# A two-layer graph network on one core: layer 0 replanned, the nodes' half product moved into it, the division put into an addition

### What does this kernel compute?

```python
# layer 0: row = src, col = dst
agg = segment_sum(x[col], row)                    # gathered rows, summed by src
deg = segment_sum(ones, row)
agg = agg / (deg[:, None] + 1e-6)
h   = relu(concatenate([x, agg], 1) @ W + b)      # W is 256 x 128: an upper half for x, a lower one for agg
x   = layernorm(x + h)
# layer 1
loop_attr = segment_sum(edge_attr, dst) / maximum(count, 1)
x_l, x_r  = x @ W_l + b_l, x @ W_r + b_r
...                                               # attention by destination, softmax per destination
x = layernorm(x + out)
```

### What does the change do?

Layer 0 gets other part sizes and step numbers, another split of the one-hot groups between ScalarE and VectorE, a finer order of the ranking, a decode by way of a transposition on TensorE, two more attribute buffers, and alternating banks for all pairs behind the last attribute sum. The tiles of the head are turned in another order, and twelve matmuls of zeros stand before the first permutation. The product of the nodes with the upper half of W0 and its bias ("half") is formed in steps 79 to 101 of layer 0 and kept in `m.x1`. The node stage then turns and multiplies the summed rows alone; the division by the degree is the scalar factor in the operation that adds the two halves, and ReLU and the residual follow as one operation on each chunk.

```diff
-        self.sizes = (45, 86, 98, 98, 98)
+        self.sizes = (57, 86, 94, 94, 94)
...
     def by_vector(self, n):
         p, i = self.groups[n]
-        return i % (2, 3, 4, 4, 4)[p] == 0
+        return i % 3 < 2 if p == 0 else i % 2 == 0
...
-        prep = {11: "tiles", 12: "upto", 13: "pick", 14: "nodes", 15: "slots", 86: "edges", 87: "firsts", 89: "ends 0",
-                91: "ends 1", 93: "flags", 95: "split"}
-        once = {(0, 0): ("count", 0), (1, 0): ("turn", 0), (2, 0): ("loc", 0)}
-        rank_at = (None, 0, 11, 31, 54)
-        rank_to = (None, 1, 14, 34, 57)
-        perm_at = (None, 2, 15, 35, 58)
-        perm_to = (None, 9, 28, 51, 74)
+        prep = {13: "tiles", 14: "upto", 15: "pick", 16: "nodes", 17: "slots", 86: "edges", 87: "firsts", 89: "ends 0",
+                91: "ends 1", 93: "flags", 66: "split"}
+        once = {(1, 0): ("count", 0), (2, 0): ("loc", 0)}
+        rank_at = (None, 0, 13, 34, 56)
+        rank_to = (None, 3, 18, 40, 62)
+        perm_at = (None, 4, 19, 41, 63)
+        perm_to = (None, 10, 31, 53, 76)
...
-            pairs_due += 1.45 if j >= 8 else 0.0
+            pairs_due += 1.45 if j >= 7 else 0.0
...
-            attr_due += 0.0 if j < 17 else 1.15 if j < 75 else 1.6
+            attr_due += 0.0 if j < 19 else 1.15 if j < 78 else 2.0
...
-                put("rank", [(p, k) for k in spread(n + 3, rank_at[p], rank_to[p], j)], 0.7)
+                put("rank", [(p, k - 1) for k in spread(2 * n + 1, rank_at[p], rank_to[p], j)], 0.7)
...
+            put("half", [(k,) for k in spread(self.NT + 1, 79, 101, j)], 0.85)
...
-    AB, OB, LB = 4, 4, 3
+    AB, OB, LB = 6, 4, 3
...
         def sum_bank(q):
-            return ps_a if q >= Q - U and q % 2 else ps_g
+            return ps_a if q > tail and (q - tail) % 2 else ps_g
...
# VectorE, decode: the row numbers now come by way of a transposition
-                link(dve.tensor_copy(edge_i[:, 0:T2], ps_v[:, 0:T2]))
-                dve.sem_inc(decoded, 1)
+                dve.tensor_copy(edge_f[0:T2, :], ps_v[0:T2, 0:P]).then_inc(decoded, 1)
+                dve.wait_ge(decoded, p + 1)
+                link(dve.tensor_copy(src2_i[0:T2, :], edge_f[0:T2, :]))
+                dve.wait_ge(edges_turned, p + 1)
+                link(dve.tensor_copy(edge_i[:, 0:T2], ps_t[:, 0:T2]))
...
# TensorE, permute
-                    mm = pe.matmul(ps_v[:, 0:T2], low[n % LB][:, u, :], high[n % LB][:, u, 0:T2], start=(t == 0),
+                    mm = pe.matmul(ps_v[0:T2, 0:P], high[n % LB][:, u, 0:T2], low[n % LB][:, u, :], start=(t == 0),
...
# VectorE, ranking: one task marks the next chunk and places the last, the next task scans
-                        if r == 0:
-                            mark_buckets(p, 0)
-                        if 1 <= r <= n:
-                            scan_chunk(p, r - 1)
-                        if r + 1 < n:
-                            mark_buckets(p, r + 1)
-                        if 3 <= r < n + 3:
-                            place_chunk(p, r - 3)
+                        if r % 2:
+                            if (r + 1) // 2 < len(plan.chunks[p]):
+                                mark_buckets(p, (r + 1) // 2)
+                            if r >= 0:
+                                place_chunk(p, r // 2)
+                        else:
+                            scan_chunk(p, r // 2)
...
# VectorE: the last addition now waits behind the one-hots of a pair or of a permutation group
-                    add_last(*last)
-                    last = (task, which[0]) if task in ("pair", "attr") else (None, 0)
+                    if task not in ("pair", "perm"):
+                        add_last(*last)
...
+                    if task in ("pair", "perm"):
+                        add_last(*last)
+                    last = (task, which[0]) if task in ("pair", "attr") else (None, 0)
...
# TensorE, layer 0
+            def half_product(n):
+                if n == 0:
+                    pe.wait_ge(split_done, 1)
+                    pe.wait_ge(loc_ready, NP)
+                else:
+                    pe.wait_ge(half_copied, n)
+                    pe.matmul(ps_t[:, P:2 * P], x_t[:], m.w0[:, 0, :], start=True, stop=False)
+                    mm = pe.matmul(ps_t[:, P:2 * P], m.ones3[:], m.bias3[:, 0:P], start=False, stop=True)
+                if n < NT:
+                    mm = pe.transpose(ps_t[:, 0:P], m.x[:, n, :], m.ident[:])
+                mm.then_inc(half_turned, 1)
...
+            for _ in range(12):
+                pe.matmul(half_g[1][:], m.zeros[:, 0:P], m.zeros[:], start=True, stop=True)
             for n in range(plan.group0[1]):
                 permute(n)
...
# ScalarE, layer 0
+                    elif task == "half":
+                        n = which[0]
+                        act.wait_ge(half_turned, n + 1)
+                        if n < NT:
+                            mm = act.copy(x_t[:], ps_t[:, 0:P])
+                        if n:
+                            mm = act.copy(m.x1[:, n - 1, :], ps_t[:, P:2 * P])
+                        mm.then_inc(half_copied, 1)
...
# VectorE, nodes
-            for c in range(NCH):
-                src_mean[c] = step.inc(dve.tensor_tensor(
-                    m.src_sum[:, chunk(c), 0:D], m.src_sum[:, chunk(c), 0:D], repeat(degree[:, 0, chunk(c)], 2, D),
-                    ALU.mult))
...
-                    dve.scalar_tensor_tensor(m.x1[:, n, :], ps[n % 3][:, 0:D], 0.0, m.x[:, n, :],
-                                             ALU.max, ALU.add).then_inc(added, 1)
+                    dve.scalar_tensor_tensor(m.x1[:, n, :], ps[n % 3][:, 0:D], degree[:, 0, n:n + 1], m.x1[:, n, :],
+                                             ALU.mult, ALU.add).then_inc(added, 1)
                 if c < NCH:
                     dve.wait_ge(added, (c + 1) * CH)
+                    link(dve.scalar_tensor_tensor(m.x1[:, chunk(c), :], m.x1[:, chunk(c), :], 0.0, m.x[:, chunk(c), :],
+                                                  ALU.max, ALU.add))
...
# TensorE, nodes
-                first = (m.x[:, n, :], m.x1[:, n, :], m.attr_sum[:, n, 0:D])[which]
-                mm = pe.transpose(ps_t[k % 3][:, 0:P], first, m.ident[:])
-                if which == 0:
-                    mm = pe.transpose(ps_t[k % 3][:, P:2 * P], m.src_sum[:, n, 0:D], m.ident[:])
-                mm.then_inc(turned, 1)
+                rows = (m.src_sum[:, n, 0:D], m.x1[:, n, :], m.attr_sum[:, n, 0:D])[which]
+                pe.transpose(ps_t[k % 3][:, 0:P], rows, m.ident[:]).then_inc(turned, 1)
...
-                    pe.matmul(out[:, 0:D], left[:, 0, :], m.w0[:, 0, :], start=True, stop=False)
-                    pe.matmul(out[:, 0:D], left[:, 1, :], m.w0[:, 1, :], start=False, stop=False)
+                    mm = pe.matmul(out[:, 0:D], mean_t[k % 4][:], m.w0[:, 1, :], start=True, stop=True)
```

More of the change, by code:

```diff
@@ L172, in __init__ @@
     def __init__(self, g):
-        self.sizes = (45, 86, 98, 98, 98)
-        self.NP = NP = len(self.sizes)
+        self.sizes = (57, 86, 94, 94, 94)
+        self.NP, self.NT = len(self.sizes), g.NT
+        NP = self.NP
         assert sum(self.sizes) == g.T and max(self.sizes) == PART
@@ L229, in steps @@
         plan = []
-        prep = {11: "tiles", 12: "upto", 13: "pick", 14: "nodes", 15: "slots", 86: "edges", 87: "firsts", 89: "ends 0",
-                91: "ends 1", 93: "flags", 95: "split"}
-        once = {(0, 0): ("count", 0), (1, 0): ("turn", 0), (2, 0): ("loc", 0)}
-        rank_at = (None, 0, 11, 31, 54)
-        rank_to = (None, 1, 14, 34, 57)
-        perm_at = (None, 2, 15, 35, 58)
-        perm_to = (None, 9, 28, 51, 74)
+        prep = {13: "tiles", 14: "upto", 15: "pick", 16: "nodes", 17: "slots", 86: "edges", 87: "firsts", 89: "ends 0",
[5 more added lines that the diff above has]
+        perm_to = (None, 10, 31, 53, 76)
         for p in range(1, NP):
             once[max(perm_at[p], 4), p] = ("count", p)
-            once[perm_to[p] + 1, p] = ("turn", p)
-            once[perm_to[p] + 2, p] = ("loc", p)
+            once[perm_to[p] + 1, p] = ("loc", p)
         def spread(count, first, last, j):
@@ L285, in steps @@
         return plan
-PART, T2MAX, NT_LAG = 98, 96, 24
+PART, T2MAX, NT_LAG = 94, 92, 24
 RING_G = 16
@@ L313, in psum @@
             return ctx.enter_context(nc.psum_tensor(name, shape, F32))
-        src_i = sb("src_i", [CR, CC, TE], I32)
-        dst_i = sb("dst_i", [CR, CC, TE], I32)
+        rows = sb("gathered", [P, RING_G * U, P + 1])
+        early = rows[:].rearrange("p k w -> p (k w)")
+        src_i, dst_i = (early[0:CR, h * CC * TE:(h + 1) * CC * TE].bitcast(I32).rearrange("r (c e) -> r c e", c=CC)
+                        for h in range(2))
         prev_i = sb("prev_i", [CR, CC], I32)
@@ L328, in layer0 @@
         pick = sb("pick", [CR, CC, K])
-        upto = m.attr_sum[:].rearrange("p n w -> p (n w)")[0:CR, 0:CC * K].rearrange("r (c k) -> r c k", c=CC)
```

(104 more changed lines are left out.)

22 lines of the change are left out of this document (6 added, 16 removed).

### What did one profiled run look like?

One profiled execution on the slowest core, in us unless ns is written; L12 is line 12 of the kernel. 1 busy time (PEld: TensorE's weight loads), 2 busy tenths in 40 slices (PEclk: granted clock), 3 DMA queues, 4 the chain that ended last, 5 costly groups with the idle time before them and its releaser, 6 DMA issues. The chain is left out here.

```text
span 1471.0 us, 29934 instructions
## 1 busy us (share of the span) xinstructions
PE 1106.2 (75%) x8067; PEld 988.3 (67%) x8067; DVE 1074.9 (73%) x2140; ACT 888.7 (60%) x2481; POOL 896.0 (61%) x896
## 2 busy tenths in 40 slices
PE   6396587669856987867897898887888788788860
PEld 5294477558745876766665787776877787777740
DVE  6755676667666755675556788898888898888866
ACT  5190299439944997573245865666666666666515
POOL 0756464675667567772006677777777777777404
PEclk9996589869977999999898999999899999999975
DMA  2111122323332334443111333333333333333101
GB/s 64 44 36 43 54 81 78 91 78 94 102 89 81 96 101 129 131 130 94 43 43 50 110 98 97 97 102 101 93 96 100 99 100 103 98 99 98 35 1 44
DMA packets 154726, 122.13 MB, mean 83 GB/s; under 512 B 19931, under 2 KB 139960, under 8 KB 154568
## 3 DMA queue, kind: packets, MB, share of 16 engines
q1 hardware_dynamic: 126888, 63.47, 15.3%
q0 software_dynamic: 27680, 56.74, 14.0%
HBM read 116.90 MB, written 3.24 MB: 82 GB/s over the span
## 5 line engine op out<-in xcount | busy, mean ns | idle before, releaser
L483 POOL DMA_INDIRECT gathered<-in_x,row_idx x416 | 417.2, 1003 | 254.7 <-issue 121.3
L1426 POOL DMA_INDIRECT xl<-xl_rows,src_idx x429 | 437.1, 1019 | 144.0 <-issue 128.3
L1704 PE MATMUL ps_cs<-w_e,attr_t 128*125 128x128 f32 x904 | 183.5, 286 | 0.0
L1705 PE MATMUL ps_cs<-src_sum,onehot_ct 128*125 x904 | 183.1, 286 | 0.0
L737 DVE TENSOR_TENSOR src_sum<-src_sum,ps_g 128x516 f32 x132 | 91.1, 690 | 109.3 <-PE ps_g L1010 102.1
L1010 PE MATMUL ps_g<-gathered,onehot_s 128*128 x1056 | 162.4, 303 | 0.2 <-DVE onehot_s L744 0.2
L929 PE MATMUL ps_w<-high,low 125*128 125x96 f32 (+2 forms) x850 | 136.5, 321 | 33.5 <-ACT low L517 21.7
L929 PEld LDWEIGHTS ps_w<-high,low 125*128 125x128 f32 x850 | 128.5, 235 | 39.0 <-ACT low L517 26.5
L1010 PEld LDWEIGHTS ps_g<-gathered,onehot_s 128*128 128x128 f32 x1056 | 149.0, 217 | 6.3 <-issue 1.1
L494 ACT ACTIVATE apart<-column,dst_lo 125x128 f32<-125x128 f32 x452 | 143.8, 389 | 6.4
L1439 ACT ACTIVATE apart<-column,dst_lo 125x128 f32<-125x128 f32 x452 | 144.2, 395 | 5.2 <-PEq L1131 5.2
(11 more groups left out here) (318 smaller groups left out, 2279.8 us busy)
## 6 DMA issues: line engine op xcount, KB each, us to landing
attr<-in_ea SPq DMA_DIRECT2D x452, 62.5 KB
attr_c<-in_ea SPq DMA_DIRECT2D x452, 62.5 KB
xl<-xl_rows,src_idx POOLq DMA_INDIRECT x449, 3.3
gathered<-in_x,row_idx POOLq DMA_INDIRECT x416
xl_rows<-x_nodes SPq DMA_DIRECT2D x5, 320.0 KB, 2.5
out<-x SPq DMA_DIRECT2D x4, 320.0 KB
out<-x SPq DMA_DIRECT2D x1, 256.0 KB
src_i<-in_src SPq DMA_DIRECT2D x1, 207.5 KB
```

The costliest lines, as they stand in the source:

```text
L483: pool.indirect_dma_start(out=rows[:, k % (RING_G * U), 0:P], out_offset=None, in_=a["x"], in_offset=bass.IndirectOffsetOnAxis(ap=row_idx[ ...
L1426: pool.indirect_dma_start(out=xl[off % RING][:, u, :], out_offset=None, in_=m.xl_rows, in_offset=bass.IndirectOffsetOnAxis(ap=m.src_idx[:, ...
L1704: pe.matmul(out, attr_t[off % 2][:, u, :], m.w_e[:], start=True, stop=False)
L1705: mm = pe.matmul(out, onehot_t[off % 2][:, u, :], m.src_sum[:, bass.ds(numbers_of["node", off][u], 1), 0:P], start=False, stop=True)
```

### How fast was the old version?

| what | value |
|---|---|
| median of three executions | 1469.17 us |
| the profiled execution: its own time, its span | 1472.82 us, 1471.0 us |
| mean granted TensorE clock | 0.903 |
| TensorE busy | 1106.2 us (75%) |
| VectorE busy | 1074.9 us (73%) |
| ScalarE busy | 888.7 us (60%) |
| GpSimd busy | 896.0 us (61%) |
| gathers of layer 0 | 416, the first at 39.8 us, the last at 674.7 us |
| layer 0 ends, the node stage begins | about 713 us |

### What did the forecast say?

The prediction took layer 0's gather chain on GpSimd as the bound; terms -15 - 15 + 2 + 7 - 8 - 10 = -39 us, some not arriving, gave 1434 us, between 1404 and 1461.

### Faster or slower?

Change in run time: -5.9%.

The changed kernel takes 1381.86 us at the median of four executions (1377.63 to 1390.90), against 1469.10 us before: 87.2 us less. The ratio is 0.9407, with a 95% interval of 0.9354 to 0.9459. The profiled execution of the changed kernel took 1390.90 us (span 1389.1 us) and was the longest of the four, so single stretches of it carry some us of spread.

A forecast was written before the change was run, and what follows sets the result against it.

The forecast's parts named there:

- both mechanisms: Layer 0: one-hot division with larger first part removes the 15.5 us hand-over wait; finer ranking takes some 15 of 62.9 us.
- The division of the one-hots: Layer 0, first hand-over: VectorE takes half the groups from ScalarE; with the larger first part, the 15.5 us wait should vanish.
- The ranking: Layer 0: ranking in smaller pieces should take some 15 of the 62.9 us GpSimd loses to a full ring.
- The gather chain as the path: Layer 0: gathers on GpSimd run without a gap to 675 us, so time lost early is lost at the end.
- The larger first part: Layer 0: 56 instead of 44 gathers give 15 us more cover at the first hand-over; first gather about 2 us later.
- The half product in layer 0 and the node stage: Layer 0: half products cost 15 us of TensorE, about 7 showing; node stage: fewer divisions and matmuls save about 10 us.
- The tail: End of layer 0: six attribute buffers and two banks for the last pairs save about 8 us.

### Why the forecast of 1434 us missed by 52 us

The forecast had the direction and named both mechanisms, but gave them 30 us together, and put the whole at 1434 us, 35 us less than before, where 87 us less were measured. The main cause of the measured gain is the two changes to the order of work in layer 0. With the old ranking tasks and their step numbers put back alone the kernel takes 1431.09 us, 49.2 us more than the changed kernel's 1381.86; with the old division of the one-hots put back alone 1418.14 us, 36.3 us more; the two alone in the old kernel give 1403.94 us, 69.3 of the 87.2 us. The two single prices come to 85.5 us, more than both changes alone give, so neither is a share of the gain. What remains, 18 to 22 us (87.2 less 69.3, or 1403.94 less 1381.86), belongs to the other parts together. For two of these no gain is seen, since undoing each left the time the same within the intervals: the new part sizes (1385.73 us without) and the half product (1382.48 us without). The others (the decode by transposition and the turned operands of the permutation, the place that is now added up in the bank, VectorE's later additions, the order of the head, buffers, banks) were not separated. The traces put what they gain ahead of the point where the row numbers of the last part are ready: 460.86 us in the changed kernel, 483.64 us with the two changes alone.

**The division of the one-hots** between ScalarE and VectorE was to save 15.5 us, GpSimd's wait for the row numbers of the second part (the first hand-over), where ScalarE was seen 38.08 of 40 us busy. It saves 36.3 us. The failing step is that one stretch was read and the row was taken for a matter of that place: in the permutations of all four later parts ScalarE was busy 290.37 of 307.09 us, and with the old division put back these four stretches take 280.93 us in place of 242.93. ScalarE needs about 2.9 us for four tiles (1.28 us of distances, 1.65 us of one-hots), VectorE, which makes the upper one-hot for every group anyway, 0.68 us for the lower one and 0.38 to 0.53 us for the values; half of the groups on each brings ScalarE, VectorE and TensorE to 86 to 88% of those stretches. The Trainium skill, "Perfetto Trace Analysis", section "Optimizing Scalar/DVE Operations", says that some operations can run on ScalarE or VectorE, and that moving some to ScalarE may make sense when VectorE is saturated. Here ScalarE was the saturated one, and moving work the other way gained 36.3 us.

**The ranking** in smaller pieces was to give back 15 of the 62.9 us for which GpSimd waited for room in the ring of gathered rows. It gives 49.2 us. The term was mis-sized because it was cut from GpSimd's waits and not from the engine that was held: TensorE stood 43.4 us between 75 and 660 us before the sums of the ranking, for places that VectorE had not made, and while it stands, the pair sums and attribute sums behind it in its queue stand too. In the old form TensorE reaches the sum of a chunk in the same task in which VectorE, after a scan and a mark, makes the place that frees the bank, and the 12 waits cost 3.6 us each on average; in the new form the place is made one task earlier, with other work between. With the old form at the new step numbers the kernel still takes 1425.99 us, so 44.1 of the 49.2 us are the form, and 39.8 of them lie in the three stretches between the permutations (200.17 us in place of 160.37). Not all of it is standing: there the granted clock was 0.60, 0.84 and 0.77 with the old form and 0.67, 0.93 and 0.93 with the new one, and the same number of matmuls was busy for 124.95 us in place of 109.12. How much of the price is the clock was not separated.

**The gather chain as the path** was the frame of the forecast: early waits of GpSimd were to come back at the end one for one. Between 75 and 660 us they went from 97.4 to 2.4 us, and the last gather came 73.1 us earlier (the gathers themselves took 436.8 us in place of 417.2), but layer 0 ended 88.1 us earlier. With the old division put back GpSimd waits only 21 us in that stretch and layer 0 ends 33.1 us later. In the eight kernels that were measured, layer 0 ends 158 to 167 us after the row numbers of the last part are ready (162.0 us before, 164.4 after). That the path is the list of steps up to those row numbers, through whichever in-order engine is slowest in each stretch, and the gathers' waits its symptom, is argued from these times and not shown. It cannot be the whole of it in the changed kernel: there 416 gathers run in 562 us with 2.4 us of waits beside the 0.3 us between two, so earlier row numbers of the later parts could not bring the last gather forward. With the old part sizes put back the last row numbers came 7.7 us later (468.56 us) and layer 0 ended only 1.3 us later.

**The larger first part** was counted with the 15.5 us at the first hand-over and with 2 us against it. Without it a wait of 12.3 us comes back, the first gather goes 6.6 us earlier, and the time does not change beyond its interval.

**The half product in layer 0 and the node stage** were forecast at 7 us more and 10 us less. The end of layer 0 came 5.1 us later with it in one profile of each; the node stage took 42.4 us with it and 42.7 without, and the time is the same. The failing step is that VectorE, once half the matmuls are gone, would run its chunk of five tiles in about 6 us. From one chunk to the next it took 4.7, 6.5, 7.7 and 6.9 us, as against 5.7, 5.8, 6.8 and 6.7 before: an operation of 0.82 us was added to it, the addition with the degree takes 0.35 us where the old one took 0.29, and VectorE still waits for products. Only three banks hold products, so TensorE stands up to 3.3 us a chunk until VectorE comes back, and then does the rest of its tiles late. In the same 43 us its granted clock is 0.80, where it was 0.96 with the old stage, and a pair of matmuls takes 0.63 us in the rows behind two of the four pauses and 0.39 later. The Trainium skill, "TensorE: Matmul & The Clock Gate", section "What's actually happening", names two states of the clock, 1.2 and 2.4 GHz; that the same pair has two durations agrees with that. TensorE was relieved of work, but VectorE was given some, and the stage became no shorter.

**The tail** was to give 8 us by buffers and banks. From the last row numbers to the end of layer 0 nothing was gained (162.0 and 164.4 us). From the last gather to that end it took 23.7 us in place of 38.7, but 20.0 us in the old kernel with the two main changes alone, without the new buffers and banks; so no gain can be put down to these, and no run undid them alone.

### What carries over to other kernels?

When engines walk one fixed list in order, look for the engine that is held at the head of its queue in each stretch, over all repetitions of the stretch, and price a change by that; waits of the engine at the end of the chain tell that something is late and not how much a repair gives. Put the producer's task one place ahead of the consumer's, with other work between, before spreading tasks over more steps. Moving matmuls out of a stage gains nothing if the engine that consumes their products gets more to do in exchange.

### What did the runs show of the hardware?

In these kernels a reduction of VectorE with a large stride was faster from PSUM than from SBUF. The kernel before added up the places into SBUF and reduced 125x430 to 125x86 there in 0.98 us; the changed kernel adds in the bank and does the same reduction from PSUM in 0.60 us (125x490 from SBUF 1.03 us, 125x470 from PSUM 0.65 us). The Trainium skill, "SBUF — State Buffer", section "Door 1: The DMA port swizzle", says that each access in SBUF that goes to a new 16-byte line pays, and here neighbours lie hundreds of bytes apart, which agrees for SBUF. From PSUM the same reduction takes no longer than the addition without a stride ahead of it (125x470: 0.65 us both); that VectorE pays no such cost there is what these rows add.
